# Moving the token embedding of batches 2 and 3 ahead of the first attention pair

### What does this kernel compute?

```python
h = _L0_tok_ref(x, L0_tok_kernel, L0_tok_bias)       # this change
h = h + _L0_attn_ref(_layernorm(h), ...)             # one head, hidden 512
h = h + _L0_ffn_ref(_layernorm(h), ...)              # 8 experts, chosen by the token's place
h = h + _L1_attn_ref(_layernorm(h), ...)             # 8 heads
h = h + _L1_ffn_ref(_layernorm(h), ...)              # 8 experts, top 2

def _L0_tok_ref(x, kernel, bias):
    sq = jnp.sum(x * x, axis=-1)
    ...
    wnorm = jnp.sqrt(jnp.maximum(wsq, 0.0))          # over a window of 9 rows
    scale = jnp.where(wnorm < 1.0, 1.0, 1.0 / (wnorm + EPS))[..., None]
    conv = jax.lax.conv_general_dilated(x, kernel, window_strides=(1,), padding='VALID', ...)
    v = conv * scale
    v_norm = jnp.maximum(jnp.abs(v), EPS)
    y = jnp.tanh(v_norm * LAM_HALF) * (v / v_norm)
    return jax.nn.relu(y + bias)
```

### Which lines change?

The embedding of batches 2 and 3 becomes a stream `e`, which stands from about the end of `a0` on, ahead of and around the start of `b0`. Its sums lie in the experts' `G1`, its tanh output in the experts' `HC` (batch 2) and `CBs[1]` (batch 3), and its matmuls use the experts' banks `PC`; batch 3 waits there for batch 2's norm and tanh. `CBs[1]` is set to zero again later. The root has a semaphore of its own. The order of the other steps is drawn up anew on every engine: for one, batch 0's `attend` stands ahead of batch 1's `keys`.

```diff
+        def sums_of(b):
+            l, n = ab_of(b)
+            if n == 0:
+                return l.SQ, l.S4, l.S8
+            free = c_lanes[0].G1[:, :, :].rearrange("p j t -> p (j t)")
+            return tuple(free[:, p * XW:(p + 1) * XW] for p in range(3))
+
+        def tok_of(b):
+            l, n = ab_of(b)
+            return l.TOK if n == 0 else (c_lanes[0].HC, CBs[1])[b % 2]
+
+        def tok_banks(b):
+            return ab_of(b)[0].P if b < LANES else PC
...
+            def pool_e(b):
+                l, n = ab_of(b)
+                yield "e.window"
+                g.wait_ge(l.x_loaded.sem, l.x_loaded.through(n))
+                if b == LANES:
+                    g.wait_ge(hid_split.sem, 2)
+                    g.wait_ge(qk_split.sem, 2)
+                    g.wait_ge(w1_split.sem, 2)
+                else:
+                    g.wait_ge(ab_lanes[0].tok_mm.sem, ab_lanes[0].tok_mm.at(n, 1))
+                link = Chain(g, l.poolA, n)
+                window(g, link, b)
+                link.end()
+                yield "e.root"
+                root(b)
...
+                yield f"{name}.window"
+                pe.wait_ge(l.window_sums.sem, l.window_sums.through(n))
+                if b == LANES + 1:
+                    pe.wait_ge(ab_lanes[0].dveA.sem, ab_lanes[0].dveA.at(n, ROOT_IN))
...
+                yield f"{name}.conv"
+                pe.wait_ge(l.x_loaded.sem, l.x_loaded.through(n))
+                if b == LANES + 1:
+                    pe.wait_ge(ab_lanes[0].tanh_done.sem, ab_lanes[0].tanh_done.through(n))
...
```

More of the change, by code:

```diff
@@ L91 @@
         b0.presets a1.window a0.window a0.root a0.rstd1 a1.root a0.split_fc1 a1.rstd1 b1.presets b0.split_qk
-        c0.split_w1 a0.rstd2 a1.rstd2 b0.rstd1 b0.qk0 b1.rstd1 b0.qk1 b1.qk0 b0.qk2 b0.qk3 b1.qk1 b1.qk2 b1.qk3
-        b0.rstd2 a2.window a2.root a2.rstd1 b1.rstd2 a3.window a3.root a3.rstd1 a2.rstd2 a3.rstd2 b2.rstd1
-        b2.qk0 b2.qk1 b3.rstd1 b3.qk0 b2.qk2 b2.qk3 b3.qk1 b3.qk2 b3.qk3 b2.rstd2 b3.rstd2
+        c0.split_w1 a0.rstd2 e2.window a1.rstd2 e2.root e3.window b0.rstd1 e3.root b0.qk0 b0.qk1 b1.rstd1 b1.qk0
+        b0.qk2 b0.qk3 b1.qk1 b1.qk2 b1.qk3 b0.rstd2 a2.rstd1 b1.rstd2 a3.rstd1 a2.rstd2 a3.rstd2 b2.rstd1 b2.qk0
+        b2.qk1 b3.rstd1 b3.qk0 b2.qk2 b2.qk3 b3.qk1 b3.qk2 b3.qk3 b2.rstd2 b3.rstd2
     """.split(),
@@ L99 @@
         a1.turn1 a0.keys a0.keys/1 a0.keys/2 a1.hid0 a1.hid0/e a1.hid1 a1.hid1/e a1.hid2 a0.keys/3 a0.emb
[L100 to L128, removed]
@@ L139 @@
[L139 to L143, removed]
@@ L144 @@
-        c3.q4 c2.e6 c2.e6/1 c3.p5 c3.e5 c3.e5/1 c3.e5/2 c3.q5 c2.e6/2 c2.q6 c3.p6 c3.e6 c3.e6/1 c3.e6/2 c3.q6
-        c2.e7 c2.e7/1 c2.e7/2 c3.e7 c3.e7/1 c3.e7/2
+        a0.emb/1 a1.hid2/e a0.emb/2 a1.hid3 a0.scores a1.hid3/e a1.queries a1.queries/1 a1.queries/2 a0.probsT
+        a1.queries/3 a0.attend a0.attend/1 a0.attend/2 a1.keys a1.keys/1 a1.keys/2 a1.keys/3 a1.emb a1.emb/1
+        a1.emb/2 a1.scores a0.turn2 a1.probsT a0.attn a1.attend a1.attend/1 a1.attend/2 a0.fc1_0 a0.fc1_1
+        a0.fc1_2 a0.fc1_3 a0.fc2 a0.fc2/1 a0.fc2/2 a0.fc2/3 a1.turn2 a0.last e2.window a1.attn e2.conv e2.conv/1
@@ new lines @@
+        e2.conv/2 a1.fc1_0 a1.fc1_1 a1.fc1_2 a1.fc1_3 a1.fc2 a1.fc2/1 e3.window e3.conv e3.conv/1 b0.turn1
+        e3.conv/2 a1.fc2/2 a1.fc2/3 b0.qk0 a1.last b0.qk0/k b0.qk1 b0.qk1/k b0.qk2 b0.qk2/k b0.qk3 b0.qk3/k
+        b0.values b1.turn1 b0.s0 b1.qk0 b0.s0/1 b1.qk0/k b0.s1 b0.s1/1 b0.s2 b0.s2/1 b0.s3 b0.s3/1 b0.s4 b0.s4/1
+        b0.s5 b0.s5/1 b0.s6 b0.s6/1 b0.s7 b1.qk1 b0.s7/1 b0.s8 b0.s8/1 b1.qk1/k b0.s9 b0.s9/1 b0.s10 b1.qk2
+        b1.qk2/k b0.s10/1 b1.qk3 b0.s11 b0.s11/1 b1.qk3/k b1.values b0.maxT b0.st0 b0.st0/1 b0.st0/2 b0.st1
@@ new lines @@
+        b1.st3/2 b1.st4 b1.st4/1 b1.st4/2 b1.av0 b1.av0/1 b1.av0/2 b1.st5 b1.st5/1 c0.turn2 b1.st5/2 b1.st6
+        c0.router b1.st6/1 b1.st6/2 a2.turn1 b1.st7 c0.first b1.st7/1 b1.st7/2 a2.hid0 a2.hid0/e b1.av1 b1.av1/1
+        b1.av1/2 c0.combT a2.hid1 b1.ctx a2.hid1/e c0.bias a2.hid2 b1.ctxT a2.hid2/e a2.hid3 c0.p0 c0.e0 c0.e0/1
+        c0.e0/2 b1.proj a2.hid3/e a2.queries a2.queries/1 a2.queries/2 a2.queries/3 c0.q0 c0.p1 a2.keys
+        a2.keys/1 a2.keys/2 a2.keys/3 a2.emb a2.emb/1 a2.emb/2 a3.turn1 c0.e1 c0.e1/1 c0.e1/2 c0.q1 a3.hid0
@@ new lines @@
+        a3.hid0/e a3.hid1 a3.hid1/e a3.hid2 a3.hid2/e a3.hid3 a3.hid3/e c0.p2 a2.scores c0.e2 c0.e2/1 c0.e2/2
+        a3.queries a3.queries/1 a3.queries/2 a3.queries/3 a3.keys a3.keys/1 c0.q2 a3.keys/2 a3.keys/3 a2.probsT
+        c0.p3 a3.emb a3.emb/1 a3.emb/2 c0.e3 a3.scores c0.e3/1 c0.e3/2 a2.attend a2.attend/1 a2.attend/2 c0.q3
+        c0.p4 a3.probsT c0.e4 c0.e4/1 c0.e4/2 a3.attend a3.attend/1 a3.attend/2 a2.turn2 c0.q4 c0.p5 a2.attn
+        c0.e5 c0.e5/1 c0.e5/2 c0.q5 a2.fc1_0 a2.fc1_1 c0.p6 c0.e6 c0.e6/1 c0.e6/2 c0.q6 a2.fc1_2 a2.fc1_3 a2.fc2
@@ new lines @@
+        a2.fc2/1 a2.fc2/2 a2.fc2/3 a3.turn2 c0.e7 c0.e7/1 c0.e7/2 a2.last a3.attn c1.turn2 c1.router a3.fc1_0
+        a3.fc1_1 a3.fc1_2 c1.first a3.fc1_3 a3.fc2 a3.fc2/1 a3.fc2/2 c1.combT a3.fc2/3 b2.turn1 c1.bias a3.last
+        c1.p0 b2.qk0 b2.qk0/k c1.e0 c1.e0/1 c1.e0/2 c1.q0 b2.qk1 b2.qk1/k b2.qk2 c1.p1 c1.e1 c1.e1/1 c1.e1/2
+        c1.q1 b2.qk2/k b2.qk3 b2.qk3/k c1.p2 c1.e2 c1.e2/1 c1.e2/2 c1.q2 b3.turn1 b2.values b2.s0 c1.p3 c1.e3
+        c1.e3/1 c1.e3/2 b3.qk0 b3.qk0/k b2.s0/1 b2.s1 c1.q3 b2.s1/1 b2.s2 b3.qk1 b2.s2/1 b2.s3 c1.p4 b2.s3/1
@@ new lines @@
+        b3.av1/1 c2.first b3.av1/2 c2.combT b3.ctx c2.bias c2.p0 b3.ctxT c2.e0 c2.e0/1 c2.e0/2 c2.q0 b3.proj
+        c2.p1 c2.e1 c2.e1/1 c2.e1/2 c2.q1 c2.p2 c2.e2 c2.e2/1 c2.e2/2 c2.q2 c3.turn2 c2.p3 c2.e3 c3.router
+        c2.e3/1 c2.e3/2 c2.q3 c3.first c2.p4 c2.e4 c2.e4/1 c2.e4/2 c3.combT c2.q4 c3.bias c3.p0 c2.p5 c3.e0
+        c3.e0/1 c3.e0/2 c3.q0 c2.e5 c3.p1 c3.e1 c3.e1/1 c3.e1/2 c3.q1 c2.e5/1 c2.e5/2 c3.p2 c3.e2 c3.e2/1
+        c3.e2/2 c3.q2 c2.q5 c3.p3 c3.e3 c3.e3/1 c3.e3/2 c3.q3 c2.p6 c3.p4 c3.e4 c3.e4/1 c3.e4/2 c3.q4 c2.e6
@@ L155 @@
[L155 to L163, removed]
-        c1.q1 b2.qk2/k b2.qk3 c1.p2 b3.turn1 b2.qk3/k c1.q2 b3.qk0 c1.p3 c1.q3 c1.p4 b3.qk0/k b3.qk1 c1.q4 c1.p5
@@ L165 @@
-        b3.qk1/k b3.qk2 c1.q5 c1.p6 b3.qk2/k b3.qk3 b3.qk3/k c1.q6 b2.st0 b2.st0/1 b2.st0/2 b2.st1 b2.st1/1
+        a1.probsT/2 a0.fc1_0 a0.fc1_1 a0.fc1_2 a0.fc1_3 a1.turn2 a1.turn2/1 a0.gelu a1.fc1_0 a1.fc1_1 e2.tanh
+        a1.fc1_2 a1.fc1_3 b0.turn1 e3.tanh b0.qk0 a1.gelu b0.qk0/k b0.qk1 b0.qk1/k b0.qk2 b0.qk2/k b0.qk3
+        b0.qk3/k b1.turn1 b1.qk0 b1.qk0/k b1.qk1 b1.qk1/k b1.qk2 b1.qk2/k b1.qk3 b1.qk3/k b0.st0 b0.st0/1
+        b0.st0/2 b0.st1 b0.st1/1 b0.st1/2 b0.st2 b0.st2/1 b0.st2/2 b0.st3 b0.st3/1 b0.st3/2 b0.st4 b0.st4/1
@@ new lines @@
+        b0.st4/2 b0.av0 b0.st5 b0.st5/1 b0.st5/2 b0.st6 b0.st6/1 b0.st6/2 b0.st7 b0.st7/1 b0.st7/2 b0.av1 b1.st0
+        b1.st0/1 b1.st0/2 b1.st1 b1.st1/1 b0.ctxT b1.st1/2 b1.st2 b1.st2/1 b1.st2/2 b1.st3 b1.st3/1 b1.st3/2
+        b1.st4 b1.st4/1 b1.st4/2 b1.av0 b1.st5 b1.st5/1 c0.turn2 b1.st5/2 b1.st6 b1.st6/1 b1.st6/2 c0.top2
+        a2.turn1 b1.st7 b1.st7/1 b1.st7/2 c0.first b1.av1 a2.hid0 a2.hid0/e a2.hid1 a2.hid1/e a2.hid2 a2.hid2/e
+        a2.hid3 b1.ctxT c0.p0 c0.q0 c0.p1 a2.hid3/e a2.queries a2.keys a3.turn1 a3.hid0 a3.hid0/e a3.hid1
@@ new lines @@
+        a3.hid1/e a3.hid2 a3.hid2/e a3.hid3 a3.hid3/e c0.q1 c0.p2 a2.exp c0.q2 a3.queries a3.keys a2.probsT
+        a2.probsT/2 c0.p3 a3.exp c0.q3 c0.p4 a3.probsT a3.probsT/2 a2.turn2 a2.turn2/1 c0.q4 c0.p5 c0.q5 c0.p6
+        a2.fc1_0 a2.fc1_1 a2.fc1_2 a2.fc1_3 c0.q6 a3.turn2 a3.turn2/1 a2.gelu c1.turn2 c1.top2 a3.fc1_0 a3.fc1_1
+        a3.fc1_2 a3.fc1_3 c1.first b2.turn1 c1.p0 a3.gelu b2.qk0 b2.qk0/k c1.q0 b2.qk1 c1.p1 b2.qk1/k b2.qk2
+        c1.q1 b2.qk2/k c1.p2 b2.qk3 b2.qk3/k c1.q2 b3.turn1 c1.p3 b3.qk0 b3.qk0/k b3.qk1 c1.q3 c1.p4 c1.q4 c1.p5
@@ L169 @@
+        b3.st1 b3.st1/1 b3.st1/2 b3.st2 b3.st2/1 b3.st2/2 b3.st3 b3.st3/1 b3.st3/2 b2.ctxT b3.st4 b3.st4/1
         b3.st4/2 b3.av0 b3.st5 b3.st5/1 b3.st5/2 b3.st6 b3.st6/1 b3.st6/2 b3.st7 c2.turn2 b3.st7/1 b3.st7/2
[L170 to L172 removed]
+        c2.top2 c2.first b3.av1 b3.ctxT c2.p0 c2.q0 c2.p1 c2.q1 c2.p2 c2.q2 c3.turn2 c2.p3 c3.top2 c2.q3
@@ L173 @@
+        c3.first c2.p4 c2.q4 c2.p5 c3.p0 c3.q0 c3.p1 c3.q1 c3.p2 c3.q2 c3.p3 c3.q3 c3.p4 c2.q5 c2.p6 c3.q4 c3.p5
+        c3.q5 c3.p6 c2.q6 c3.q6
     """.split(),
@@ L176 @@
         a1.scale1 a1.turn1 a0.queries a0.keys a0.emb a0.scores a0.scores/1 a0.scores/2 a0.probsT a0.recip
-        a1.queries a1.keys a0.attend a0.moments2 a1.emb a1.scores a1.scores/1 a1.scores/2 a0.scale2 a0.scale3
-        a1.probsT a0.attn a1.recip a1.attend a1.moments2 a1.scale2 a1.scale3 a0.fc2 a0.last a1.attn a0.result
-        b0.norm1 b0.scale1 b0.bias b0.turn1 a1.fc2 a1.last a1.result b1.norm1 b0.qk0 b0.qk1 b1.scale1 b0.qk2
-        b1.bias b1.turn1 b0.qk3 b0.values b0.s0 b0.s0/1 b0.s1 b0.s1/1 b0.s2 b0.s2/1 b0.s3 b0.s3/1 b0.s4 b0.s4/1
@@ L186 @@
```

(109 more changed lines are left out.)

137 lines of the change are left out of this document (72 added, 65 removed).

### What did one profiled run look like?

One profiled execution on the slowest core, in us unless ns is written; L12 is line 12 of the kernel. 1 busy time (PEld: TensorE's weight loads), 2 busy tenths in 40 slices (PEclk: granted clock), 3 DMA queues, 4 the chain that ended last, 5 costly groups with the idle time before them and its releaser, 6 DMA issues.

```text
span 346.8 us, 5322 instructions; the slowest of 8 cores (342.2 to 346.8 us)
## 1 busy us (share of the span) xinstructions
PE 310.0 (89%) x1964; PEld 252.0 (73%) x1964; DVE 215.3 (62%) x637; ACT 185.5 (53%) x387; POOL 79.9 (23%) x106
## 2 busy tenths in 40 slices
...
DMA packets 3330, 7.57 MB, mean 22 GB/s; under 512 B 428, under 2 KB 2408, under 8 KB 3048
## 3 DMA queue, kind: packets, MB, share of 16 engines
...
## 4 chain that ended last, share of the span: by engine, by line
PE 59%; DVE 23%; ACT 8%; POOL 3%; DMA 2%; issue 2%; SPq 1%; DVEq 0%
PE PC L993 7%; DVE MX L1357 6%; PE P L906 5%; PE P L742 5%; PE P L890 4%; ACT ET L1112 3%; PE P L681 3%; PE P L867 3%; PE P L752 3%; PE P L993 3%; DVE KZ L1341 3%; PE P L682 3%; PE P L683 3%; PE P L708 3%; PE P L780 2%; DMA XX<-in_x 2%
## 5 line engine op out<-in xcount | busy, mean ns | idle before, releaser
L1357 DVE TENSOR_REDUCE MX<-P 124x1 f32<-124x367 f32 x96 | 44.4, 530 | 2.4 <-PE P L867 2.1
L1112 ACT ACTIVATE ET<-P 124x372 f32<-124x372 f32 (+1 forms) x96 | 39.8, 496 | 6.6 <-PE P L906 5.3
L993 PE MATMUL PC<-W,G 128*124 128x128 f32 x288 | 37.4, 273 | 0.3 <-ACT G L1141 0.3
L993 PEld LDWEIGHTS PC<-W,G 128*124 128x124 f32 x288 | 35.9, 186 | 2.0 <-ACT G L1141 1.1
L1141 ACT ACTIVATE G<-PC,C 128x372 f32<-128x372 f32 x48 | 26.9, 574 | 17.3 <-PE PC L683 17.1
L906 PE MATMUL P<-Q,KZ 128*124 128x372 f32 (+1 forms) x96 | 32.5, 394 | 2.4 <-DVE Q L1368 1.3
L867 PE MATMUL P<-KZ,Q 128*124 128x372 f32 x96 | 32.3, 406 | 0.1
L607 POOL TENSOR_TENSOR smA<-smA,POWER 124x3 f32<-124x3 f32 (+1 forms) x12 | 12.2, 1021 | 83.0 <-DVE smA L1264 59.5
L641 POOL TENSOR_TENSOR smB<-smB,POWER 124x3 f32<-124x3 f32 x8 | 7.2, 897 | 97.1 <-DVE smB L1173 97.1
L1446 DVE SCALAR_TENSOR_TENSOR HC<-PC,CB,HC 124x128 f32<-124x128 f32 x72 | 20.7, 344 | 12.1 <-PE PC L993 11.7
L906 PEld LDWEIGHTS P<-Q,KZ 128*124 128x124 f32 (+1 forms) x96 | 16.5, 183 | 15.9 <-ACT ET L1112 10.1
...
## 6 DMA issues: line engine op xcount, KB each, us to landing
...
```

What stands on the lines that cost most here:

```text
L993: mm = pe.matmul(tm((e + 1) % 2, k.PC)[:, c, :], chunk(k.G1[:, (2 * e + j) % 4, :], c), w("w2", 2 * e + j), start=(j == 0), stop=(j == 1))
L1112: s.activation(l.ET[0:rows, h % ET_HEADS, k, :], l.P[0:rows, st_bank(i), 0:NT], ACT.Exp, scale=FACTOR).then_inc(l.exp1.sem, 1)
L1357: v.tensor_reduce(l.MX[:, u // CH, u % CH:u % CH + 1], l.P[0:TP, (1 + u) % 3, 0:L], AX.X, ALU.max)\
```

### How fast was the old version?

| what | value |
|---|---|
| median of 3 runs | 348.54 us (348.33 to 589.65) |
| the profiled execution, its own time | 348.63 us |
| its span (slowest core, core 3) | 346.8 us |
| busy: PE, DVE, ACT, POOL | 310.0, 215.3, 185.5, 79.9 us |
| chain that ended last | PE 59%, DVE 23%, ACT 8%, POOL 3% |
| convolution matmuls, L708 | 120 in all, 17.0 us |
| window sums of batch 2 on POOL, L502 to L505 | 134.62 to 138.27 us |
| Tanh of batch 3, L1019 | at 165.79 us, a Gelu before (159.39 us, L1141) and behind it (167.56 us), no table load between |
| first score maximum, L1357 | 93.53 us |

### What was expected?

The prediction took TensorE to bound the stretch from 160 to 214 us that gives up work. From 348.5 us it took off 8 us late and added 4 us early: 344.5 us, range 340.5 to 348.5 us.

### Faster or slower?

Faster: a run takes 1.2% less time than it did.

| | before | after |
|---|---|---|
| median | 348.73 us | 343.83 us |
| ratio | | 0.9878, 95% interval 0.986 to 0.9897 |
| span of the profiled core | 346.8 us (core 3) | 341.6 us (core 4) |
| PE busy | 310.0 us, 89% | 310.0 us, 91% |

The kernel is 1.2% faster, 4.9 us by the medians. TensorE's busy time is the same 310.0 us: nothing was saved in work, only idle time.

The account below looks back on a forecast made before the run.

Parts of the forecast that it names:

- late gain: 160 to 214 us, TensorE-bound: 7.86 us of batch 2 and 3 embedding matmuls leave the chain, giving about 8 us.
- early loss: Embedding put between 65 and 80 us, where TensorE's 6.0 us of holes can't all be filled: 4 us lost.
- can start earlier: Behind the departed matmuls, the second layer-0 pass, its experts and last attention pair move up; about 8 us late.
- the two waits that it named: Batch 0's rstd 2 to 3 us later behind batch 3's GpSimd window sum; its turn behind batch 3's 3.4 us convolution.
- The gain of 1 us: Batch 0's attend before batch 1's keys, first score no longer behind batch 1's projections: perhaps 1 us back.
- The way to the other side: First attention pair, VectorE busy 93 to 110 us: pushed 9 us or more later, late gain only repays, near 350 us.
- Table loads: Tanh between Gelus on ScalarE: needed no table load before, so none counted.

### Why was the prediction right?

**Main cause.** The kernel went from 348.73 to 343.83 us because the embedding of batches 2 and 3 left the stretch behind the first attention pair, and the order of all steps was redrawn with it: batch 2's layer 0 then starts 9.2 us sooner relative to the end of batch 0's attention. From batch 0's last rstd (the `pow` on GpSimd that ends a norm's statistics) to batch 2's first it is 4.03 us, where it was 13.28. The gain took three things together: the move, the new later part of the order and its new early part. With the embedding moved and the old order kept, the distance stayed 12.73 us and the kernel took 352.1 us. With the embedding moved and only the later part of the order redrawn, so that batch 2's norm and turn move up, the distance was 4.03 us, but the time still 347.2 and 348.6 us. The last 4 us come from the redrawn early part, with which batch 0's last rstd stands at 138.4 instead of 141.4 us (medians of the eight cores). Without the move neither order that was run gains: the new early order took 351.6 us, the whole new order with the embedding left where it was 360.3 us. (Whether some other order could gain with the embedding in its old place, and what the move gives with the early part alone, wasn't tried.)

**Direction and net time: right, the net by luck.** 344.5 us was forecast from 8 us gained late and 4 us lost early; 343.83 was measured. On the slowest cores the late gain was 11.6 us and the early loss 6.4: both terms were too small, and the errors cancel.

**The late gain, said to be the 7.86 us of matmuls that leave a TensorE-bound stretch: mis-sized and half misread.** From batch 0's last rstd to the end it was 11.6 us (213.0 us before, 201.4 us after). TensorE was full from 160 to 214 us, but only batch 3's 3.93 us lay there, and they did come back: with the move alone the way from batch 2's first rstd to its second was 3.8 us shorter on five of eight cores. Batch 2's 3.93 us lay from 138.8 to 143.7 us, where TensorE was busy for 7.31 of 8.00 us and batch 2's own chain (window sums, root, Tanh, norm) set the pace: the move alone took 0.5 us off the distance, and leaving out four fifths of the convolutions in the old place 0.14 us. What the prediction didn't have is that everything behind "can start earlier" only if each queue is redrawn so that it does; with the old order TensorE was left idle for 3.4 of 17 us from 143 to 160 us, at a clock of 0.70 on the slowest core. Of the 2.4 us that come after batch 2's first rstd, 1.9 us are the late order's work in the last attention pair: from batch 3's first rstd there to batch 2's last it is 53.6 us on every core of the four profiled kernels with the old late order and 51.7 us or less on every core of the five with the new one, wherever the embedding stands.

**The early loss, said to be 4 us: 6.4 us** (5.5 by the medians of the cores). Its direction was right, and so were the two waits that it named, though not their sizes. 4.9 of the 6.4 us are there at batch 0's turn: its rstd, said to come 2 to 3 us later behind batch 3's window sum on GpSimd, came 2.7 us later (76.61 to 79.31 us), but only 1.0 us of this is the queue, and the rest a later input; the turn stood 1.1 us longer behind batch 3's convolution, for which 3.4 us had been named. Two things weren't in the prediction: 1.1 us in which the scaling with that rstd waits on VectorE behind a small step of batch 3, and that some of VectorE's instructions ran longer beside the window sums (1.19 instead of 0.55 us for one that stands ahead of the norm).

Putting batch 3's embedding behind batch 0's turn in all queues took 1.5 us off the 6.4. Leaving out four fifths of the convolution in the new place took nothing off (343.9 us): TensorE waited 2.06 us for its operand instead and ran on at the lower clock level, and the same small step held the scaling back. The new early order is no part of the loss here: it costs 3.0 us at batch 0's last rstd when nothing else is changed, but with the embedding moved it gives 2.5 to 3 us back (138.4 against 140.9 and 141.4 us, medians of the cores). Where the remaining 1.5 us inside the attention come from wasn't isolated. The gain of 1 us from batch 0's attend ahead of batch 1's keys didn't reach the attention: by the medians batch 0's second rstd came 1.8 us sooner and batch 1's 0.4 us, and with the new early order alone the attention's first rstd still came 0.8 us later.

**The way to the other side,** an early loss of 9 us or more that eats the gain, came near in the form of the move without the new order: 8.0 us late at batch 0's last rstd, with 4.1 us of late gain to repay it, 352.1 us.

**Table loads: right.** Tanh stands between Gelus at 79.47 us in the changed kernel, and no load of a table was recorded with it; both kernels have 14 in all.
